# Score and value products of an attention ordered over four quarters of the TensorE array, with new orders on three engines

## The edit

On TensorE the scores of a tile are no longer ordered by sequence (b) but so that four consecutive products use four different quarters of the array. The bank of a score is now chosen by the half of the rows (odd) instead of the sequence, so the places of the heads in the tile sm change, and the value products read them through place(h). The value products take the two sequences in turn. Each group signals once at its end instead of once for each half, and the counts of the waits follow. VectorE adds the mask in two operations, one for each bank, that cover both sequences. GpSimd does the subtraction before the remainders of the weights. ScalarE evacuates a second block of keys before the exponential. VectorE evacuates queries(5) before sums(), and has one more piece of routing between residual() and x2().

```diff
@@ -256,6 +256,10 @@
         x_tiles = x.rearrange("(j a) l d -> (a l) j d", a=2)
         ctx_tiles = ctx.rearrange("(j a) l d -> j (a l) d", a=2)
         out_tiles = out.rearrange("(g j a) l d -> g (a l) j d", a=2, j=TPG)
+
+        def place(h):
+
+            return h // 4 * 4 + h % 2 * 2 + h // 2 % 2
 
         def tiles(c):
             return slice(c * TPG, (c + 1) * TPG)
@@ -492,13 +496,13 @@
                 n = q * ATT_SLOTS + s
                 if n == 7:
                     marks()
-                weights_of(n, 0, weights_rest)
-                weights_of(n, 1, weights_rest)
                 if t.live:
 
                     m, st = sm[t.slot].rearrange("p h b k -> p (h b) k"), stat[t.slot]
                     pool.wait_ge(dve_max, t.n(1, 1))
                     tt(m, m, over(st[:, 0, :], [P, H, S], 2), ALU.subtract).then_inc(pool_sub, 1)
+                weights_of(n, 0, weights_rest)
+                weights_of(n, 1, weights_rest)
                 if t3.live:
 
                     pool.wait_ge(act_x2t, t3.n(2, 2))
@@ -638,12 +642,13 @@
                     shares(n // TPG - 3)
                 if t.live and s % 2 == 0:
                     keys(0)
+                    keys(2)
                 if t1.live:
                     m = sm[t1.slot].rearrange("p h b k -> p (h b k)")
                     act.wait_ge(pool_sub, t1.n(1, 1))
                     activation(m, m, ACT.Exp).then_inc(act_exp, 1)
                 if t.live and s % 2 == 0:
-                    for k in range(2, HP, 2):
+                    for k in range(4, HP, 2):
                         keys(k)
                 if n == 0:
                     normed(1, x1, pool_r2, act_x1)
@@ -1005,10 +1010,11 @@
                     some_routing(n, 1)
                     queries(3)
                     some_routing(n, 1)
+                if t.live and s % 2 == 0:
+                    queries(5)
                 if t1.live and s % 2 == 0:
                     sums()
                 if t.live and s % 2 == 0:
-                    queries(5)
                     queries(7)
                 if t1.live:
                     values()
@@ -1018,7 +1024,7 @@
                     some_routing(n, 1)
                 if t3.live:
                     residual()
-                if t3.live:
+                    some_routing(n, 1)
                     x2()
                 if n >= NT:
                     units_of(unit, n, 0)
@@ -1027,11 +1033,12 @@
                     dve.wait_ge(dve_maskb, 1)
                 if t.live:
 
-                    for b in range(2):
-                        dve.wait_ge(pe_s, t.n(2, b + 1))
-                        mb = maskb[:, t.q * 8 + (2 * t.k + b), :] if isinstance(q, int) else maskb[:, bass.ds(t.n(2, b), 1), :].rearrange("p b k -> p (b k)")
-                        tt(sm[t.slot][:, :, b, :], bank(2 + b).rearrange("p (h k) -> p h k", h=HP), over(mb, [P, HP, S], 1), ALU.add).then_inc(dve_masked, 1)
-                    dve.wait_ge(dve_masked, t.n(2, 2))
+                    dve.wait_ge(pe_s, t.n(1, 1))
+                    for odd in range(2):
+                        last = tt(sm[t.slot].rearrange("p (f o) b k -> p o f (b k)", o=2)[:, odd, :, :], bank(2 + odd).rearrange("p (f k) -> p f k", f=HP // 2),
+                                  over(maskb[:, 2 * n:2 * n + 2, :].rearrange("p b k -> p (b k)"), [P, HP // 2, 2 * S], 1), ALU.add)
+                    last.then_inc(dve_masked, 1)
+                    dve.wait_ge(dve_masked, t.n(1, 1))
                     red(stat[t.slot][:, 0, :], sm[t.slot].rearrange("p h b k -> p (h b) k"), AX.X, ALU.max).then_inc(dve_max, 1)
                 if n == 0:
                     plus_x(3)
@@ -1180,7 +1187,7 @@
                 if c < NRC:
 
                     if (g, c) == (0, 0):
-                        pe.wait_ge(dve_masked, 2 * NT)
+                        pe.wait_ge(dve_masked, NT)
                         pe.wait_ge(act_spread, 2)
                         pe.wait_ge(act_ct, 1)
                     if g == 1 and c == 0:
@@ -1237,8 +1244,8 @@
                                 if some(t2.n(2, k + 1)):
                                     pe.wait_ge(dve_v, t2.n(2, k + 1))
                             elif k < 4:
-                                if some(t1.n(2, k - 1)):
-                                    pe.wait_ge(dve_masked, t1.n(2, k - 1))
+                                if some(t1.n(1, 1)):
+                                    pe.wait_ge(dve_masked, t1.n(1, 1))
                             else:
                                 pe.wait_ge((act_z, dve_zq)[k % 2], t.n(HP // 4, k // 2 - 1))
                             if k == 0:
@@ -1307,27 +1314,23 @@
 
                     pe.wait_ge(act_z, (t if s % 2 == 0 else t1).n(HP // 4, HP // 2))
                     pe.wait_ge(dve_zq, (t if s % 2 == 0 else t1).n(HP // 4, HP // 2))
-                    for b in range(2):
-                        if s % 2:
-                            pe.wait_ge(dve_masked, t1.n(2, b + 1))
-                        if b and t2.live:
-                            pe.wait_ge(act_at, t2.n(1, 1))
-                            pe.wait_ge(dve_v, t2.n(2, 2))
+                    if s % 2:
+                        pe.wait_ge(dve_masked, t1.n(1, 1))
+                    for i in range(2 * H):
+                        odd, side, b, four = (i + i // 2) % 2, i % 2, i // 4 % 2, i // 8
+                        rows, pair = slice(odd * DK, (odd + 1) * DK), 2 * four + side
                         tokens = slice(s % 2 * P + b * S, s % 2 * P + (b + 1) * S)
-                        for h in range(H):
-                            rows = slice(h % 2 * DK, (h % 2 + 1) * DK)
-                            last = mm(bank(2 + b)[(h % 2) * S:(h % 2 + 1) * S, (h // 2) * S:(h // 2 + 1) * S], qt[rows, h // 2, tokens], kt[rows, h // 2, tokens], start=True, stop=True)
-                        last.then_inc(pe_s, 1)
+                        last = mm(bank(2 + odd)[side * S:(side + 1) * S, (2 * four + b) * S:(2 * four + b + 1) * S], qt[rows, pair, tokens], kt[rows, pair, tokens], start=True, stop=True)
+                    last.then_inc(pe_s, 1)
                 if t2.live:
 
-                    if not t.live:
-                        pe.wait_ge(act_at, t2.n(1, 1))
-                        pe.wait_ge(dve_v, t2.n(2, 2))
-                    for b in range(2):
+                    pe.wait_ge(act_at, t2.n(1, 1))
+                    pe.wait_ge(dve_v, t2.n(2, 2))
+                    for i in range(2 * H):
+                        b, h = (i + i // 2) % 2, i // 4 * 2 + i % 2
                         keys = slice(b * S, (b + 1) * S)
-                        for h in range(H):
-                            last = mm(bank(4 + b)[(h % 2) * DK:(h % 2 + 1) * DK, (h // 2) * S:(h // 2 + 1) * S], v_sl[t2.two][keys, h, :], at[t2.two][keys, h, :], start=True, stop=True)
-                        last.then_inc(pe_o, 1)
+                        last = mm(bank(4 + b)[(h % 2) * DK:(h % 2 + 1) * DK, (h // 2) * S:(h // 2 + 1) * S], v_sl[t2.two][keys, h, :], at[t2.two][keys, place(h), :], start=True, stop=True)
+                    last.then_inc(pe_o, 2)
                 if t3.live:
 
                     pe.wait_ge(dve_x2, t3.n(1, 1))
```

## The program it belongs to

```python
q = (query_sequence @ Wq + bq).reshape(b, tq, H, DQ)        # H, DQ = 16, 64
kv = key_value_sequence @ Wkv + bkv
k = kv[..., :H * DK].reshape(b, tkv, H, DK)
v = kv[..., H * DK:].reshape(b, tkv, H, DV)
scores = jnp.einsum('bqhd,bkhd->bhqk', q, k) / jnp.sqrt(jnp.float32(DK))
scores = jnp.where(key_value_padding_mask[:, None, None, :], neg_inf, scores)
if apply_causal_mask:
    causal = jnp.tril(jnp.ones((tq, tkv), dtype=bool))
    scores = jnp.where(causal[None, None, :, :], scores, neg_inf)
attn = jax.nn.softmax(scores, axis=-1)
out = jnp.einsum('bhqk,bkhd->bqhd', attn, v).reshape(b, tq, H * DV)
return out @ Wo + bo
```

## Baseline

| | before |
|---|---|
| median of three runs | 399.5 us (397.61 to 399.58) |
| profiled execution, its own time | 398.96 us |
| its span in the profile | 397.0 us |
| PE (TensorE matmul) busy | 344.7 us, 87% |
| PEld (TensorE weight load) busy | 275.0 us, 69% |
| DVE (VectorE) busy | 301.3 us, 76% |
| ACT (ScalarE) busy | 207.5 us, 52% |
| POOL (GpSimd) busy | 222.7 us, 56% |
| chain that ended last | PE 48%, DVE 29%, POOL 9%, ACT 7% |

### Profiler output for the unedited kernel

One profiled execution on the slowest core, in us unless ns is written; L12 is line 12 of the kernel. 1 busy time (PEld: TensorE's weight loads), 2 busy tenths in 40 slices (PEclk: granted clock), 3 DMA queues, 4 the chain that ended last, 5 costly groups with the idle time before them and its releaser, 6 DMA issues.

```text
span 397.0 us, 9131 instructions
## 1 busy us (share of the span) xinstructions
PE 344.7 (87%) x3621; PEld 275.0 (69%) x3621; DVE 301.3 (76%) x669; ACT 207.5 (52%) x391; POOL 222.7 (56%) x241
## 2 busy tenths in 40 slices
PE   0498977999999999988989979869879889999991
PEld 0224666999999898987989868647547466777760
DVE  3977787785666877887778866877698988988851
ACT  3354373444635365343453465625684686786661
POOL 0447275555647166252552645466755677797891
PEclk9999999999999999999999997969998999999996
DMA  3980040000000000000000000000000010000010
GB/s 77 350 223 15 0 122 2 15 2 16 3 2 17 0 17 2 2 3 0 3 2 2 4 0 2 2 0 0 1 2 0 1 29 0 0 28 0 2 28 26
DMA packets 11853, 9.92 MB, mean 25 GB/s; under 512 B 1402, under 2 KB 10403, under 8 KB 11811
## 3 DMA queue, kind: packets, MB, share of 16 engines
q1 hardware_dynamic: 11810, 9.33, 8.2%
HBM read 8.28 MB, written 1.05 MB: 24 GB/s over the span
## 4 chain that ended last, share of the span: by engine, by line
PE 48%; DVE 29%; POOL 9%; ACT 7%; issue 3%; DMA 1%; SPq 1%; DVEq 0%; ACTq 0%; POOLq 0%
PE psum L1057 6%; PE psum L1059 5%; PE psum L1058 5%; PE psum L1319 4%; DVE cst L975 3%; POOL att_a L501 3%; PE psum L1168 3%; PE psum L1278 3%; PE psum L1169 3%; PE psum L1170 3%; PE psum L1192 3%; PE psum L1329 3%; PE psum L1076 2%; DVE v L969 2%; DVE cst L1035 2%
## 5 line engine op out<-in xcount | busy, mean ns | idle before, releaser
L461 POOL TENSOR_TENSOR parts<-nat,parts 128x512 fp32r<-128x512 f32 x48 | 61.8, 1297 | 20.6 <-ACT parts L620 14.4
L1057 PE MATMUL psum<-parts 128*128 128x256 f32 (+1 forms) x160 | 51.5, 322 | 8.1 <-ACT att_d L628 3.9
L598 ACT ACTIVATE att_d<-psum 128x512 f32<-128x512 f32 x63 | 37.6, 597 | 30.9 <-PE psum L1059 30.2
L484 POOL TENSOR_TENSOR lnst<-lnst,eps 128x1 f32<-128x1 f32 x16 | 3.0, 189 | 84.5 <-DVE lnst L996 84.5
L1058 PE MATMUL psum<-parts 128*128 128x256 f32 (+1 forms) x160 | 48.7, 305 | 0.0
L1059 PE MATMUL psum<-parts 128*128 128x256 f32 (+1 forms) x160 | 48.7, 304 | 0.0
L920 DVE TENSOR_TENSOR att_d<-psum,att_d 128x512 f32<-128x512 f32 x55 | 37.9, 689 | 11.7 <-ACT att_d L598 11.0
L1168 PE MATMUL psum<-parts 128*128 128x512 f32 x72 | 40.3, 560 | 3.5 <-DVE att_d L896 2.5
L501 POOL TENSOR_TENSOR att_a<-att_a,cst 128x1024 f32<-128x1024 f32 x16 | 30.5, 1905 | 18.1 <-DVE cst L1035 18.0
L1057 PE MATMUL psum<-x2t_hi,parts 128*128 128x512 f32 x72 | 31.4, 436 | 9.5 <-DVE v L969 2.8
L1057 PEld LDWEIGHTS psum<-parts 128*128 128x128 f32 x160 | 30.8, 192 | 12.2 <-ACT att_d L628 4.7
(11 more groups left out here) (201 smaller groups left out, 872.3 us busy)
## 6 DMA issues: line engine op xcount, KB each, us to landing
x_sb<-x SPq DMA_DIRECT2D x4, 256.0 KB, 5.6
ctx<-ctx SPq DMA_DIRECT2D x16, 64.0 KB, 1.9
out<-att_d SPq DMA_DIRECT2D x4, 256.0 KB, 2.4
att_a<-L_xattn_Wq SPq DMA_DIRECT2D x1, 512.0 KB
att_a<-L_xattn_Wkv SPq DMA_DIRECT2D x1, 512.0 KB
att_c<-L_xattn_Wkv SPq DMA_DIRECT2D x1, 512.0 KB, 6.6
bv_b<-L_xattn_bkv SPq DMA_DIRECT2D x1, 512.0 KB, 7.4
wo_sb<-L_xattn_Wo SPq DMA_DIRECT2D x1, 512.0 KB, 9.4
```

The source lines that it names most:

```text
L461: tt(in_lo[c % 3], inner_sl[c % IN_SLOTS], f32(in_hi[c % IN_SLOTS]), ALU.subtract).then_inc(pool_inlo, 1)
L598: activation(relu_sl[c % 3], bank(h_bank(g, c)), ACT.Relu).then_inc(act_relu, 1)
L1057: mm(out, w[0], v[0], start=True, stop=False)
```

## On the chip

The kernel now needs 1.0% less time.

The kernel after takes 395.04 us (median; 393.16 to 395.29) against 399.12 us before in the same comparison: ratio 0.9895, 95% interval 0.986 to 0.993. It is faster by 4.1 us, where 16 were forecast. The profiled execution spans 393.1 us against 397.0.

What follows compares the result with a forecast made beforehand. TensorE and VectorE were taken to share the bound where the change acts. Savings of 9 + 6 + 2 = 17 us, less 1 for waits that move, took 399.5 to 383.5 us, with a range of 373 to 396 us.

Steps and rivals of the forecast that it cites:

- Four quarters at once: TensorE's score and value products: 20 ns a pass instead of about 32 and 28, so 1.3 us less a tile.
- The tiles that TensorE bounds: About seven tiles where TensorE is busy throughout: its saving counts in full, 9 us.
- the second for 2 us with other small ones: Earlier evacuations by ScalarE and VectorE, whose lateness stops TensorE, with a few steps like GpSimd's later remainder: perhaps 2 us.
- The tiles that VectorE shares: The other nine tiles, where VectorE soon ends the wait: half of TensorE's saving counts, 6 us.
- the other terms: 9 us from TensorE-bound tiles, 2 us from small reorderings and earlier evacuations, less 1 us for waits that move.
- The orders in the routed tiles: Routing fills VectorE's 0.93 us wait ahead of x2; GpSimd's 1.25 us weight remainder goes behind the subtraction on the chain.
- Later masking: Masking on VectorE now waits for both halves of the scores, but started after the last score pass was issued: little cost.
- The slower case: Array overlaps only two quarters, passes near 30 ns, waits for both halves add 0.3 us a tile: about 404 us; slower 0.07.

## Review

### Why the prediction had the direction right and the size wrong

**The main cause.** The change made the kernel 4.1 us faster instead of 16 because the eight tiles whose steps also carry the routing of the feed-forward part gave nothing, and because the waits that took the place of the saved work cost TensorE its clock. In the routed tiles VectorE's ordered work sets the pace, with short pieces of GpSimd between. With TensorE kept at full clock by idle matmuls in its waits, the eight tiles took 102.0 us with four quarters, against 102.0 us with two quarters and the same new orders, and 101.4 us before the change. Taking the maximum over 8 of the 64 keys in those tiles took 7.5 us of work from VectorE and left TensorE's as it was. The kernel became 7.3 us faster with the idle matmuls in place, and 9.3 us faster without them.

**Four quarters at once.** The forecast took 20 ns for a 64x64 pass. Measured were 16 ns against 28 to 32 before, so TensorE saved 1.8 us a tile and not 1.3. The mechanism was right here and the size too careful. The Trainium skill, TensorEngine Tiling (Array Packing), "64×64 Mode (4 tiles)", lists the four quarters as tiles of their own, and under "Key Properties" says that different tiles can load weights and multiply in parallel. The trace agrees: 64 loads of the scores took 1.02 us where 32 took 1.01. For the scores the PSUM bank was changed with the order, so that each half of the rows now has its own; for the value products each half had its own bank already and only the order changed, and they too went from 28 to 16 ns.

**The tiles that TensorE bounds.** The forecast counted TensorE's saving in full in seven tiles, 9 us. Measured were 6.5 us up to the eighth tile, with the new orders in it. TensorE did bound these steps before: 78% of the chain that ended last between the marks of tiles 2 and 8 is TensorE, and 46% after. Once the products were short, the chain in these steps went through the softmax on three engines too, and 0.9 us a tile came out of the 1.8 saved (5.4 us in six tiles). The four quarters alone, with the orders as before, brought 1.2 us there, and the new orders alone, with TensorE as before, 1.5: with the four quarters alone TensorE's weight loads stood still for 4.8 us between 60 and 119 us, behind keys that ScalarE evacuated only after the exponential, and with both parts together no longer. So the shorter products pay in full only with the early evacuation, as far as the trace tells; no run isolates it from the other new orders. The forecast had added these as separate terms, the second for 2 us with other small ones.

**The tiles that VectorE shares.** This is the step that failed. The forecast read VectorE at 21.31 us busy of 25.1 and TensorE at 23.08, took it that both share the bound in nine such tiles, and counted half of TensorE's saving there, 6 us. Measured were minus 2.5 us: 103.9 us from tile 8 to tile 16 against 101.4. That is 8.5 of the 12 us missing; against the other terms, 9 + 2 - 1 = 10 us, stand the 6.5 us up to tile 8. TensorE's share of 92% says little here, as the ends of matmuls are modelled. The trace before has a better answer, the chain that ended last in the same two tiles and what VectorE waited for there (us in total, times, longest):

```profile
by line: DVE v L969 10.3%; DVE cst L975 9.8%; DVE cst L1035 9.8%; DVE att_a L1033 9.6%; POOL att_a L501 7.5%; POOL parts L446 5.0%; DVE att_d L961 4.5%; POOL lnst L486 4.5%; issue 4.3%; ACT att_a L644 4.3%; DVE u_sb L870 3.8%; DVE cst L985 
```

```profile
DVE cst L985 <- POOL lnst L486: 1.9, 2, 0.9
DVE cst L975 <- ACT att_a L644: 0.5, 1, 0.5
DVE att_d L961 <- PE psum L1059: 0.4, 1, 0.4
```

No matmul is on that chain, and VectorE waited 0.4 us for TensorE in 25.1. Over all eight routed tiles before, from 128.2 to 229.6 us, the chain goes through TensorE in two stretches alone, 9 us from 135.4 and 9 us from 186.2; elsewhere a shorter matmul had nothing to shorten.

**What was not in the forecast: the clock.** The saved time became waits of TensorE for x2, the normalised result of an earlier tile: 22 us between 60 and 260 us. Behind waits of 1.7, 3.9, 1.8, 2.9 and 1.8 us between 119 and 229 us the granted clock fell to 0.50, for 26.6 us in all, where before it stayed at 1.00. Over the whole attention 41.0 us were at half clock (1.2 instead of 2.4 GHz) against 10.1 before. Filling the waits with useless matmuls brought the clock back and the time from 395.0 to 391.0 us. Of the 3.9 us in the profiled spans 1.9 lie from tile 8 to tile 16 and 0.9 behind it, and 1.1 stood ahead of the first idle matmul, so the clock took between 1.9 and 2.8 us.

**The orders in the routed tiles.** Even at full clock, with two quarters or with four, these tiles took 0.6 us more than before. One reason is seen in the trace, though no run isolates it. With a piece of routing more ahead of x2 and the subtraction ahead of the remainders, other small routing operations of VectorE stand beside GpSimd's long ones, and some become several times longer. For the same 192 instructions between the marks of tiles 8 and 16 VectorE was busy 82.2 us before and 83.7 us in both kernels with the new orders at full clock. The scan over 128x128 took 0.41 us before with GpSimd silent, and takes 1.56 us beside the subtraction. First before, then VectorE and GpSimd of the kernel with idle matmuls (start us, us, engine, line, operation):

```profile
161.33 0.41 DVE L833 TENSOR_TENSOR_SCAN u_sb<-u_sb 128x128 f32<-128x128 f32 x1
```

```profile
148.62 1.56 DVE L840 TENSOR_TENSOR_SCAN u_sb<-u_sb 128x128 f32<-128x128 f32 x1
```

```profile
148.00 1.90 POOL L505 TENSOR_TENSOR att_a<-att_a,cst 128x1024 f32<-128x1024 f32 x1 [1.18 <-DVE cst L1044]
149.86 1.41 POOL L452 TENSOR_TENSOR parts<-nat,parts 128x512 fp32r<-128x512 f32 x1
```

The scan ends at 150.18 us, after GpSimd's first operation has ended at 149.90. The Trainium skill, SBUF — State Buffer, "SBUF: two separate sides", calls the port pair that VectorE and GpSimd share an exclusive lock for a whole instruction, also where a VectorE operation has two inputs in SBUF and the GpSimd operation reads SBUF. Both hold here, and the rows fit that rule.

**Later masking, as good as free.** Waiting for both halves of the scores was expected to cost little. In the kernel after, masking waited 1.0 us in all for scores in its 28 operations between 60 and 260 us, against 2.5 us before. That held.

**The slower case.** The forecast's way to 404 us rested on the array overlapping only two quarters, with passes still near 30 ns. The 16 ns rule it out.

### What to carry to other kernels

Two engines that both look busy for nine tenths of a step are not both its bound: follow the chain that ended last through such steps, and count a saving on an engine that the chain doesn't touch as zero, not as half. Ask of every saving on TensorE where the engine will stand still instead, and what the clock will be behind that wait; idle matmuls in the wait are a cheap test of it. Where one change shortens an engine's work and another removes its stall, measure them together, since here 1.2 and 1.5 us apart were 5.4 us together in the same six tiles. And compare stretches as well as medians: two kernels here gained by their medians what lay for a good part outside the steps that they changed.

### What the runs showed of the hardware

- The passes of fp32 products of 64x64, two for each product, follow each other after 16 ns with four quarters in turn, and after 28 to 32 ns with two, whether the two share their rows (values before) or not (scores before).
- The granted clock fell to half behind waits of 1.7 to 1.8 us too, partly with shorter waits just ahead of them, and stayed there for 3.4 to 6.8 us at a time, while waits of 1.2 us left it at full.
- Useless work can pay: 62 idle matmuls more, and the kernel took 391.0 instead of 395.0 us.
- A VectorE scan of 128x128 on data in SBUF took 0.41 us with GpSimd silent and 1.56 us beside a 1.90 us GpSimd subtraction.
